# A selective scan in four chunks: later chunks projected inside the scan, dA in SBUF, and part of the products with C on GpSimd

**Profile.** The page is one execution under the profiler, slowest core; times in us unless marked ns, Lnnn a source line. Parts: engine busy times, 40 slices in busy tenths (PEclk is TensorE's granted clock), DMA queues, the critical chain, the costliest instruction groups (busy, mean ns, idle before and its releaser), DMA issues.

```text
span 965.6 us, 8631 instructions
## 1 busy us (share of the span) xinstructions
PE 751.2 (78%) x2526; PEld 344.1 (36%) x2527; DVE 827.4 (86%) x1200; ACT 377.3 (39%) x530; POOL 578.8 (60%) x536
## 2 busy tenths in 40 slices
PE   3445958577777878589677897859289999999997
PEld 1122423111111225245333453424245544444443
DVE  4889845799899588899998989984999999999796
ACT  1130156655454446211111111101087668776730
POOL 1000200377664177777777777777777777777775
PEclk9765989787789988556666565657578999999899
DMA  5000018000000321121221222226484665554532
GB/s 128 0 0 1 0 37 174 4 0 1 0 1 0 79 65 50 49 53 47 52 52 49 52 52 52 52 73 163 95 199 118 150 149 131 138 132 117 117 75 60
DMA packets 33173, 66.71 MB, mean 69 GB/s; under 512 B 12432, under 2 KB 13712, under 8 KB 32144
## 3 DMA queue, kind: packets, MB, share of 16 engines
q1 hardware_dynamic: 17056, 32.92, 15.1%
q0 software_dynamic: 15360, 31.49, 12.7%
q10 hardware_dynamic: 720, 1.86, 0.9%
HBM read 54.95 MB, written 3.67 MB: 61 GB/s over the span
## 4 chain that ended last, share of the span: by engine, by line
DVE 37%; PE 20%; POOL 16%; issue 9%; ACT 2%; DMA 1%; DVEq 1%; POOLq 0%; SPq 0%; ACTq 0%
POOL got L826 15%; DVE scratch L1297 6%; DVE scratch L1375 5%; PE PS L1717 5%; PE PS L862 3%; DVE scratch L1703 3%; DVE PS L1294 3%; DVE scratch L1382 3%; DVE prodg L837 2%; PE PS L1250 2%; PE PS L1500 2%; PE PS L1235 2%; DVE scratch L1302 2%; DVE prodg L842 1%; DVE XN L1703 1%
## 5 line engine op out<-in xcount | busy, mean ns | idle before, releaser
L826 POOL DMA_INDIRECT got<-corner_table,idx_slot x405 | 395.3, 976 | 123.4 <-issue 119.8
L1235 PE MATMUL PS<-parts,selb 96*128 96x512 bf16 (+1 forms) x256 | 103.7, 521 | 91.4 <-DVE scratch L1297 41.9
L1717 PE MATMUL PS<-scratch,UZ 128*128 128x512 f32 (+1 forms) x288 | 135.6, 621 | 2.9 <-DVE scratch L1703 2.9
L862 PE MATMUL PS<-ln_g,w 128*128 128x32 f32 x576 | 108.7, 358 | 0.0
L862 PEld LDWEIGHTS PS<-ln_g,w 128*128 128x128 f32 x576 | 106.3, 285 | 0.0
L826 POOL DMA_INDIRECT got<-corner_table,idx_all x75 | 77.8, 1037 | 35.2 <-issue 21.7
L1250 PE MATMUL PS<-scratch,wt 128*64 128x512 f32 x256 | 97.6, 853 | 1.2 <-DVE scratch L1382 1.2
L868 ACT ACTIVATE G<-PS 128x32 f32 (+1 forms) x32 | 6.2, 195 | 231.2 <-PE PS L862 231.1
L1235 PEld LDWEIGHTS PS<-parts,selb 96*128 96x128 bf16 x256 | 20.0, 111 | 205.7 <-DVE scratch L1297 59.5
L1695 ACT ACTIVATE scratch<-UZ,knot 128x512 f32<-128x512 f32 (+1 forms) x128 | 81.6, 708 | 0.4
L1351 POOL TENSOR_TENSOR scratch<-scratch 128x1024 f32<-128x1024 f32 x16 | 37.6, 2351 | 71.0 <-DVE scratch L1366 48.5
(11 more groups left out here) (357 smaller groups left out, 1303.1 us busy)
## 6 DMA issues: line engine op xcount, KB each, us to landing
UZ<-dense_rows SPq DMA_DIRECT2D x24, 512.0 KB, 5.7
got<-corner_table,idx_slot POOLq DMA_INDIRECT x405, 2.8
UZ<-dense_rows SPq DMA_DIRECT2D x96, 64.0 KB, 2.3
XN<-ln_g SPq DMA_DIRECT2D x6, 256.0 KB, 5.9
got<-corner_table,idx_all POOLq DMA_INDIRECT x75
X<-in_x SPq DMA_DIRECT2D x4, 256.0 KB, 5.0
corner_table<-scratch SPq DMA_DIRECT2D x2, 512.0 KB, 5.1
UZ<-scratch SPq DMA_DIRECT2D x4, 256.0 KB, 4.2
```

The lines of the kernel that those rows point to most:

```text
L826: pool.indirect_dma_start(got[:, slot, tap, :, :].rearrange("p k c -> p (k c)"), None, tables[b], bass.IndirectOffsetOnAxis(ap=index[:, ta ...
L862: last = nc.tensor.matmul(group_psum(slot), w3[:, t, :], colgs[slot][:, t * C:t * C + C], start=False, stop=(t == n - 1))
L1235: last = nc.tensor.matmul(PS[:, first + n, :], selb[:, which, j, :], parts[:, bass.ds(i * CHUNK + n * BANK, BANK)], start=True, stop=True)
L1717: last = nc.tensor.matmul(PS[:, n % 4, :], steps[rows, j, :, :].rearrange("p b c -> p (b c)"), ramps[k][rows, j, :], start=(j == 0), stop= ...
```

**Starting point.**

| what | value |
| --- | --- |
| median of three runs | 970.76 us |
| the profiled execution's own time | 967.44 us |
| its span in the profile | 965.6 us |
| VectorE busy over the span | 827.4 us (86%) |
| GpSimd busy over the span | 578.8 us (60%) |
| ScalarE busy over the span | 377.3 us (39%) |
| VectorE busy in 185 to 310 us (scan of the first image) | 116.61 of 125.00 us |
| GpSimd busy in 185 to 310 us | 86.88 us |
| ScalarE busy in 185 to 310 us | 68.13 us |
| TensorE clock granted in 185 to 310 us | 0.78 of full speed |

**Task.**

```python
u = jax.nn.silu(jnp.swapaxes(xc, 1, 2))
x_dbl = u @ W_xproj.T
dt, Bm, Cm = jnp.split(x_dbl, [dt_rank, dt_rank + d_state], axis=-1)
delta = jax.nn.softplus(dt @ W_dt.T + b_dt)
A = -jnp.exp(A_log)

def step(h, xs):
    d_t, B_t, C_t, u_t = xs
    dA = jnp.exp(d_t[..., None] * A)
    h = dA * h + (d_t * u_t)[..., None] * B_t[:, None, :]
    y = jnp.einsum('bdn,bn->bd', h, C_t)
    return (h, y)
...
y = y * jax.nn.silu(z)
return y @ W_out.T
```

**Modification.** Only chunk 0 (and the first part of chunk 1) is projected before the scan; chunks 1 to 3 are finished inside it, in PSUM banks 6 and 7. The exp of dA goes to two buffers in SBUF instead of those banks, dBu has three buffers, and every pair has a state buffer of its own, whose last column is the next chunk's carry. Of the 32 products with C, 11 go to GpSimd, with C copied to SBUF by ScalarE; GpSimd also gets the last part of B and C and du of chunks 1 to 3. The softplus takes one clamp before the exp and one maximum with the logarithm after it, both on VectorE, in place of two operations and a sum. The functions `wait_c_read` and `add_first` wait for, and add, the product of a step on the engine that makes it. The core of the diff:

```diff
-        log_tmps = [got_flat[:, 0:L], XN[:, 1, :]]
+        log_tmp = XN[:, 1, :]
+        prodg = sb("prodg", [P, TAPS, 4, C])
+
+        def got_chunk(k):
+            return got_flat[:, k * CHUNK:(k + 1) * CHUNK]
+
+        coef_flat = coef[:, :, :, :].rearrange("p g t k -> p (g t k)")
+        log_first = [got_chunk(0), got_chunk(1)]
         Bs = [chunk_buffer(1), chunk_buffer(2)]
-        dBu = [chunk_buffer(8), got_flat[:, L:L + CHUNK]]
+        Cs = [got_chunk(3), g[:, 0:CHUNK]]
+        dBu = [chunk_buffer(8), got_chunk(4), chunk_buffer(5)]
         dus = [chunk_buffer(0), chunk_buffer(4)]
-        prodg = sb("prodg", [P, TAPS, 4, C])
+        dAs = [chunk_buffer(3), got_chunk(2)]
+        states = [G3_0[:, k * CHUNK:(k + 1) * CHUNK] for k in range(4)] + [
+            UZ[:, L + HALF + k * CHUNK:L + HALF + (k + 1) * CHUNK] for k in range(2)] + [
+            coef_flat[:, k * CHUNK:(k + 1) * CHUNK] for k in range(2)]
+        left_over = prodg[:, :, :, :].rearrange("p t k c -> p (t k c)")[0:DI, 0:CHUNK]
...
+        U_BANKS = (0, 1, 6, 7)
+
+        def first_delta(pe, c, bank):
+            for n in range(2):
+                last = nc.tensor.matmul(PS[:, bank + n, :], wdt[:, :], u[:, (2 * c + n) * BANK:(2 * c + n + 1) * BANK],
+                                        start=True, stop=True)
+            last.then_inc(pr["dt_psum"], 1)
+
+        def first_b_and_c(pe, c, bank):
+            for n in range(2):
+                last = nc.tensor.matmul(PS[0:96, bank + n, :], wt[:, W_BC:W_BC + 96],
+                                        u[:, (2 * c + n) * BANK:(2 * c + n + 1) * BANK], start=True, stop=True)
+            last.then_inc(pr["bc_psum"], 1)
+
+        def first_high(act, c, bank):
+            act.wait_ge(pr["bc_psum"], c + 1)
+            nc.scalar.activation(parts[:, c * CHUNK:(c + 1) * CHUNK], banks(bank, 2, slice(0, 96)), ACT.Copy).then_inc(pr["hi_done"], 1)
+
+        def first_middle(act, c):
+            act.wait_ge(pr["r_read"], c + 1)
+            nc.scalar.activation(parts[0:DI, c * CHUNK:(c + 1) * CHUNK], left_over, ACT.Copy).then_inc(pr["mid_done"], 1)
+
         def softplus_exp(act, c):
-            cols = slice(c * CHUNK, (c + 1) * CHUNK)
             act.wait_ge(pr["clamp_done"], c + 1)
-            nc.scalar.activation(log_tmps[0][:, cols], log_tmps[0][:, cols], ACT.Exp).then_inc(pr["exp_done"], 1)
+            nc.scalar.activation(log_first[c % 2], log_first[c % 2], ACT.Exp).then_inc(pr["exp_done"], 1)
 
         def softplus_log(act, c):
-            cols = slice(c * CHUNK, (c + 1) * CHUNK)
             act.wait_ge(pr["exp_done"], c + 1)
-            nc.scalar.activation(log_tmps[0][:, cols], log_tmps[0][:, cols], ACT.Ln, bias=1.0).then_inc(pr["log_done"], 1)
+            nc.scalar.activation(log_first[c % 2], log_first[c % 2], ACT.Ln, bias=1.0).then_inc(pr["log_done"], 1)
+
+        def first_left(v, c, bank):
+            v.wait_ge(pr["hi_done"], c + 1)
+            if c:
+                v.wait_ge(pr["parts_ready"], c)
+            nc.vector.tensor_tensor(left_over, banks(bank, 2, slice(0, DI)), parts[0:DI, c * CHUNK:(c + 1) * CHUNK],
+                                    ALU.subtract).then_inc(pr["r_read"], 1)
+
+        def first_low(engine, ops, c):
+            part = parts[0:32, c * CHUNK:(c + 1) * CHUNK]
+            engine.wait_ge(pr["mid_done"], c + 1)
+            ops.tensor_tensor(part, left_over[0:32, :], part, ALU.subtract).then_inc(pr["parts_ready"], 1)
+
+        def first_clamp(v, c, bank):
+            v.wait_ge(pr["dt_psum"], c + 1)
+            nc.vector.tensor_scalar(log_first[c % 2], banks(bank, 2), V(V_BDT), 20.0, ALU.add, ALU.min).then_inc(pr["clamp_done"], 1)
+
+        def first_softplus(v, c, bank):
+            v.wait_ge(pr["log_done"], c + 1)
+            nc.vector.scalar_tensor_tensor(dl[:, c * CHUNK:(c + 1) * CHUNK], banks(bank, 2), V(V_BDT), log_first[c % 2],
+                                           ALU.add, ALU.max).then_inc(pr["delta_ready"], 1)
 
...
+            for n in range(4):
+                u_bank(n)
+            pe.wait_ge(pr["u_done"], 2)
+            first_delta(pe, 0, 4)
+            first_b_and_c(pe, 0, 2)
+            for n in range(4, 8):
+                u_bank(n)
             for c in range(NCHUNK):
+                pe.wait_ge(pr["u_done"], 5 + c)
+                z_chunk(pe, 0, c, U_BANKS[c])
+            pe.wait_ge(pr["r_read"], 1)
+            first_b_and_c(pe, 1, 2)
+            pe.wait_ge(pr["z_done"], 4)
+            first_delta(pe, 1, 6)
+            broadcast(pe, 0, 0, 0, 0, (pr["parts_ready"], 1))
+            broadcast(pe, 0, 0, 1, 2, (pr["r_read"], 2))
...
+            for n in range(4):
+                silu_u(n)
+            first_high(act, 0, 2)
+            silu_u(4), silu_u(5)
+            first_middle(act, 0)
+            silu_u(6), silu_u(7)
             for c in range(NCHUNK):
                 silu_z(c)
             nc.scalar.preload_act_table_set("natural_log_exp_and_others")
             softplus_exp(act, 0), softplus_log(act, 0)
+            first_high(act, 1, 2)
             copy_b(act, 0)
 
-            preactivation(0), left(0), preactivation(1), low(0), left(1), preactivation(2), low(1), left(2)
+            first_clamp(v, 0, 4)
+            first_left(v, 0, 2)
+            first_low(v, nc.vector, 0)
+            first_softplus(v, 0, 4)
+            first_du(v, nc.vector, 0)
+            first_left(v, 1, 2)
+            first_clamp(v, 1, 6)
...
+        POOL_C = ((0, 2, 4), (0, 2, 4), (0, 4), (0, 2, 4))
+        ON_POOL = [c * PAIRS + j for c in range(NCHUNK) for j in POOL_C[c]]
+        ON_DVE = [s for s in range(LAST) if s not in ON_POOL]
...
         def helped_tensor(pe, c):
 
             for j in range(PAIRS):
                 s = c * PAIRS + j
                 if s + 1 < LAST:
-                    broadcast(pe, c, j + 1, 1, 2, (sc["hc_done"], s + 2))
+                    wait_c_read(pe, s)
+                    broadcast(pe, c, j + 1, 1, 2, None)
                 if s + 3 < LAST:
                     broadcast(pe, c, j + 3, 0, 0, (sc["b_used"], s + 4))
                 if j == 0:
                     start_y(pe, c, c)
-                add_states(pe, c, j)
+                if s in ON_DVE:
+                    add_first(pe, s)
+                if j >= 2 and s - 2 in ON_POOL:
+                    add_first(pe, s - 2)
+                if j == 3 and c + 2 < NCHUNK:
+                    pe.wait_ge(pr["delta_ready"], c + 2)
+                    first_b_and_c(pe, c + 2, 6)
+                if j == 7 and c + 2 < NCHUNK:
+                    pe.wait_ge(pr["r_read"], c + 3)
+                    first_delta(pe, c + 2, 6)
                 if c == NCHUNK - 1 and j in (5, 6):
                     output_first(pe, j - 5)
 
...
             act.wait_ge(sc["b_psum"], s + 1)
             nc.scalar.activation(Bs[s % 2], banks(0, 2), ACT.Copy).then_inc(sc["b_used"], 1)
 
+        def copy_c(act, s):
+            k = ON_POOL.index(s)
+            act.wait_ge(sc["c_psum"], s + 1)
+            if k >= 2:
+                act.wait_ge(sc["y_done"], added(ON_POOL[k - 2]))
+            elif k == 1:
+                for of in (xn_in[0][1], xn_in[1][0], xn_in[1][1]):
+                    act.wait_ge(of, 16 * 4)
+            nc.scalar.activation(Cs[k % 2], banks(2, 2), ACT.Copy).then_inc(c_copied[0], 1)
+
         def helped_scalar(act, c):
             act.wait_ge(pr["delta_ready"], c + 1)
             for j in range(PAIRS):
                 s = c * PAIRS + j
-                act.wait_ge(sc["h_done"], s + 2)
-                nc.scalar.activation(banks(6, 2), dl[:, c * CHUNK:(c + 1) * CHUNK], ACT.Exp,
+                act.wait_ge(sc["h_done"], s + 1)
+                nc.scalar.activation(dAs[s % 2], dl[:, c * CHUNK:(c + 1) * CHUNK], ACT.Exp,
                                      scale=negA[:, j:j + 1]).then_inc(sc["exp_done"], 1)
-                if c < 2 and j == 4:
-                    softplus_exp(act, c + 2)
-                if c < 2 and j == 5:
-                    softplus_log(act, c + 2)
                 if s + 1 < LAST:
                     copy_b(act, s + 1)
+                if j and s - 1 in ON_POOL:
+                    copy_c(act, s - 1)
+                if c == 0 and j == 0:
+                    first_middle(act, 1)
+                if c + 1 < NCHUNK and j == 2:
+                    softplus_exp(act, c + 1), softplus_log(act, c + 1)
+                if c + 2 < NCHUNK and j == 5:
+                    first_high(act, c + 2, 6)
+                if c + 2 < NCHUNK and j == 7:
+                    first_middle(act, c + 2)
+
+        def first_du(engine, ops, c):
+            engine.wait_ge(pr["delta_ready"], c + 1)
+            ops.tensor_tensor(dus[c % 2], dl[:, c * CHUNK:(c + 1) * CHUNK], u[:, c * CHUNK:(c + 1) * CHUNK],
+                              ALU.mult).then_inc(sc["du_done"], 1)
 
         def helped_gpsimd(pool, c):
             pool.wait_ge(sc["du_done"], c + 1)
             for j in range(PAIRS):
```

(131 more changed lines are left out.)

**Predicted.** The first image's scan was the bound: scans and GpSimd's work, 190.8 us together from about 168 less some 5 at handovers, end near 354 instead of 311.3, 43 us later, giving 1014 us, range 995 to 1030.

**After the run.** Run time went up by 4.5%.

The changed kernel takes 1013.41 us (median of four runs, 1013.19 to 1013.71) against 970.13 us before (median of four; a fourth run joined the three above): the ratio is 1.0447, with a 95% interval of 1.0429 to 1.0466, so 43.3 us are lost. The profiled execution took 1013.19 us, its span in the profile is 1011.4 us. TensorE, VectorE and ScalarE keep their shares of the span nearly; GpSimd's busy time rose by 66.7 us, VectorE's by 31.6 us, though VectorE gave 11 products away.

A forecast was written before the change was run, and what follows sets the result against it.

The forecast's parts named there:

- That the scan excludes GpSimd: First image's scan: with dA and dBu both in SBUF, scans of 2.35 us and GpSimd's 2.36 us operations exclude each other.
- That the times add up: First image's scan stage: GpSimd's 115.6 us plus 75.2 us of scans make 190.8 us, less some 5 us at handovers.
- That the front gains 15 us: Before the scan: with only chunk 0 projected, ScalarE's chain ends about 167, first scan starts near 170 instead of 185.4 us.
- The sum: End of the first image's scan: last scan near 354 instead of 311.3 us, 43 us later, all behind it shifted equally.
- The other side: Scan stage without exclusion: GpSimd's 115.6 and VectorE's about 116 us run side by side, kernel about 950 us; faster had 0.22.
- The products on GpSimd: Scan stage: 11 products with C of 1.22 us each leave VectorE and count among GpSimd's 49 operations of 2.36 us.

**Why the prediction was right.**

The main cause of the 43.3 us is the place of dA. The change moved it from PSUM to SBUF, so that the first image's scan has both its tensor operands in SBUF, and such a scan and a two-input GpSimd operation in SBUF do not run side by side. With the scan's decay alone read from PSUM again, as a constant (so that the recurrence leaves dA out), and every other instruction and wait kept, the kernel took 949.6 us, 0.981 of the kernel before on the same chip. With dA alone moved to SBUF in the kernel before, it took 1010.3 us, 1.045 of before, as much as the whole change (1.0447).

- **That the scan excludes GpSimd.** The prediction drew this from two rows in which a subtraction on VectorE with both inputs in SBUF and a GpSimd multiply held each other up, and took the scan to be alike. It is: a scan issued behind a multiply took 4.43 us instead of 2.35, and GpSimd's 32 dBu a mean of 3.2 us instead of 2.35. The Trainium skill, page "SBUF — State Buffer", section "Who interferes with whom", says that a VectorE instruction with two SBUF inputs contends with a GpSimd instruction that reads SBUF; the trace agrees, for a scan too. That GpSimd's reading is what matters, and not its writing, no run here shows.
- **That the times add up.** The prediction added 115.6 us of GpSimd and 75.2 us of scans, 190.8 us, and took 5 us off for handovers. From the first dBu (175.16 us) to the end of the last scan (358.53 us) it was 183.4 us, 2.4 us less than the 185.8 it had. That this came out so near is in part luck, as two sizes it had wrong pull against each other. A scan that had waited ended 2.14 to 2.16 us after its release, some 0.2 us sooner than its 2.35, where the prediction took 0.1: undisturbed, the scans make 75.2 us and GpSimd's operations 114.5 (as they took with the decay in PSUM), 189.7 together, but they covered 178.6 us, so overlaps saved about 11 us and not 5. And for 4.7 us neither was under way, for which the prediction had no term.
- **That the front gains 15 us.** This term was mis-sized. The prediction had the first dBu at about 168 us and the first scan near 170 instead of 185.4; they came at 175.16 and 177.54 us. The gain was 7.8 us, half of it. The prediction had followed ScalarE's chain, up to the copy of B that releases the first dBu, and given it 17 us; it took 24.2 us (150.83 to 174.98). Between its first u and the start of that copy ScalarE (ACT) worked for 13.87 us and stood idle for 9.3, and its waits were all for TensorE (PE), which was busy for 21.19 us of the stretch. The last of them, 1.95 us, was for TensorE's broadcast of B, which stands in TensorE's order behind the projections of chunk 1. The copy was not alone in coming late: du, which the same multiply reads, was ready at 173.7 us. In the first row the window and its length come first, then busy time and count of each engine and the granted clock of TensorE; the second is VectorE's du.

```profile
150.83:173.96 23.13, 21.19 (x48) 7.06 (x46) 6.50 (x6) 13.87 (x18) 0.00 (x0) 0.82 0.72 151
```

```profile
172.46 1.23 DVE L1405 TENSOR_TENSOR scratch<-XN,UZ 128x1024 f32<-128x1024 f32 x1
```

- **The sum.** The last scan ended at 358.5 us, where 354 was forecast: the front was 7 us late, the added times 2.4 us short. The forecast of 1014 us lies 0.6 us beside 1013.41, closer than its terms were, and that closeness is luck: the last scan ended 47.3 us later than before; some 1.5 us came back behind it, so that the profile's span grew by 45.8 us; and the median grew by 43.3, as the profiled execution before (967.44 us) was 2.7 us faster than its median.
- **The other side.** For the case without exclusion the prediction named about 950 us, with both engines done at about 290 us. With the decay read from PSUM the last scan ended at 296.5 us, as the front came late there too (first scan at 177.88 us), and the kernel took 949.6 us, beside a kernel before of 967.37 us, lower than the one the forecast began from. The rest of the change is worth 17.8 us there, and the place of one operand takes that and 43 us more.
- **The products on GpSimd.** With all 32 products back on VectorE and dA still in SBUF, the kernel took 987.9 us, 1.0215 of before. A product given to GpSimd freed 1.22 us on VectorE, and yet under exclusion the stage was 2.2 us longer for each, its share of the copies of C included.

**What to carry to other kernels.**

Before an operand of a VectorE instruction is moved from PSUM to SBUF, look whether that leaves it with two tensor inputs in SBUF while GpSimd computes: here 75 us of scans and 115 us of GpSimd work, which ran side by side with the decay in PSUM, turned into a sum. Such a wait shows as a longer duration and a higher busy share, not as idle time, so compare the mean time of the same instruction and shape between the two traces; 129.95 us of "busy" scans held 54.8 us of waiting. Moving work from VectorE to GpSimd did not pay while the two took turns: the 11 products, with their copies of C, lengthened the stage by 24.3 us. What they are worth with dA in PSUM, no run shows by itself.

**What the runs showed of the hardware that was not expected.**

Which engine goes next is not settled by which came first. In the trace of the changed kernel the scan of 182.00 us was issued while GpSimd had an operation under way, and three GpSimd operations that began later (183.85, 186.16 and 188.46 us) went ahead of it, 10.93 us in all. Two more scans, at 232.55 and 280.25 us, stayed 8.04 and 7.95 us, as two later GpSimd operations went ahead of each. The three are the second scans of the chunks in which GpSimd also makes the low part, the last of the three parts of B and C; the second scan of the last chunk, which has none, took 3.66 us. With all products back on VectorE only the first of the three was passed, by one operation (5.20 us). Elsewhere the two took turns, as in this stretch of the timeline of after, where the GpSimd product of 336.60 us waited for the scan that had come before it:

```profile
232.55 8.04 DVE L1432 TENSOR_TENSOR_SCAN G<-got,G,scratch 128x1024 f32<-128x1024 f32 x1
...
233.81 2.34 POOL L1420 TENSOR_TENSOR ln_g<-G,ln_g 128x1024 f32<-128x1024 f32 x1
...
236.11 2.33 POOL L1415 TENSOR_TENSOR scratch<-scratch 128x1024 f32<-128x1024 f32 x1
...
334.30 2.35 POOL L1415 TENSOR_TENSOR got<-scratch 128x1024 f32<-128x1024 f32 x1
...
334.44 4.37 DVE L1432 TENSOR_TENSOR_SCAN G<-got,G,scratch 128x1024 f32<-128x1024 f32 x1 [2.24 <-POOL scratch L1415]
336.60 4.35 POOL L1420 TENSOR_TENSOR ln_g<-G,ln_g 128x1024 f32<-128x1024 f32 x1
```

What decides it was not tried and stays open; that the low part has to do with it, no run shows.
